# A two-layer block on one core: where the values and the gate of the second layer are projected

## The diff under test

At the end of layer 0 only queries and keys are projected, in two pairs of PSUM banks that alternate by group. The silu of the last group stands ahead of the copies of queries 1 and of the high part of group 2 in ScalarE's order. Values and gate are projected in layer 1 between the two slot passes: behind each of the score sums 6 to 13 stands one piece (one group of the values, then of the gate; three matmuls), and ScalarE copies it out behind its copy of that sum. The store and the return loads of the values move there too, and the two waits for their return at the start of the score products go away; the wait now stands ahead of the first value product.

```diff
-                            for j in range(4):
-                                if n > 0:
-                                    pe.wait_ge(qv_out if j % 2 == 0 else kg_out, 2 * n - 1 + j // 2)
-                                nc.tensor.matmul(pj(j), wh1[:, j, :], xh[:, sl], start=True, stop=False)
-                                nc.tensor.matmul(pj(j), wh1[:, j, :], xl[:, sl], start=False, stop=False)
-                                nc.tensor.matmul(pj(j), wl1[:, j, :], xh[:, sl], start=False, stop=True).then_inc(qkv_ready, 1)
+                            for j in range(2):
+                                if n > 1:
+                                    pe.wait_ge(q_taken if j == 0 else k_taken, n - 1)
+                                bank = pj(2 * (n % 2) + j)
+                                nc.tensor.matmul(bank, wh1[:, j, :], xh[:, sl], start=True, stop=False)
+                                nc.tensor.matmul(bank, wh1[:, j, :], xl[:, sl], start=False, stop=False)
+                                nc.tensor.matmul(bank, wl1[:, j, :], xh[:, sl], start=False, stop=True).then_inc(qk_ready, 1)
...
                         take_q(0)
                         take_xh(1)
-                        take_v(0)
                         scale_first(3)
+                        silu_of(3)
                         take_q(1)
                         take_xh(2)
-                        silu_of(3)
-                        take_v(1)
                         take_q(2)
                         take_xh(3)
-                        take_v(2)
                         take_q(3)
-                        take_v(3)
...
                         take_k(0)
                         take_xl(1)
-                        take_g(0)
                         norm1_of(2)
...
                         take_k(1)
                         take_xl(2)
-                        take_g(1)
                         norm1_of(3)
                         take_k(2)
                         take_xl(3)
-                        take_g(2)
                         take_k(3)
-                        take_g(3)
...
+                        sp.wait_ge(v_taken, GROUPS)
+                        sp.dma_start(v_d.rearrange("h d b n -> (h d) (b n)"), spare).then_inc(stored_v, 16)
+                        sp.wait_ge(stored_v, 16)
+                        for b in range(BATCH):
+                            sp.dma_start(vv[b * HEADS:(b + 1) * HEADS, :, :], v_d[:, :, b, :]).then_inc(v_back, 16)
...
-                        pool.wait_ge(v_back, 16 * BATCH)
...
+                            pool.wait_ge(v_back, 16 * BATCH) if t == 0 else None
...
+                        def take_projected(i):
+                            j, n = divmod(i, GROUPS)
+                            act.wait_ge(vg_ready, i + 1)
+                            dst, bias = ((spare, COL["b1v"]), (gate[:, :], COL["bgate"]))[j]
+                            nc.scalar.activation(dst[:, n * BANK:(n + 1) * BANK], acc_p[:, i & 1, :], ACT.Identity,
+                                                 bias=cols[:, bias:bias + 1]).then_inc(v_taken if j == 0 else g_taken, 1)
...
-                        take_sums(NO - 4)
+                        for s in range(4, NO):
+                            take_sums(1)
+                            take_projected(s - 6) if 0 <= s - 6 < 2 * GROUPS else None
...
+                        act.wait_ge(stored_v, 16)
                         y_copy(0, 0)
...
-                        dve.wait_ge(v_back, 16 * BATCH)
...
-                        score_sums(4, NO)
+                        def project(i):
+
+                            j, n = divmod(i, GROUPS)
+                            sl = slice(n * BANK, (n + 1) * BANK)
+                            pe.wait_ge(bT_out, 2)
+                            if i >= 2:
+                                pe.wait_ge(v_taken if i - 2 < GROUPS else g_taken, divmod(i - 2, GROUPS)[1] + 1)
+                            nc.tensor.matmul(acc_p[:, i & 1, :], wh1[:, 2 + j, :], xh[:, sl], start=True, stop=False)
+                            nc.tensor.matmul(acc_p[:, i & 1, :], wh1[:, 2 + j, :], xl[:, sl], start=False, stop=False)
+                            nc.tensor.matmul(acc_p[:, i & 1, :], wl1[:, 2 + j, :], xh[:, sl], start=False, stop=True).then_inc(vg_ready, 1)
+
+                        for s in range(4, NO):
+                            score_sums(s, s + 1)
+                            project(s - 6) if 0 <= s - 6 < 2 * GROUPS else None
```

More of the change, by code:

```diff
@@ L213, in layer0_block @@
                 y_stored, y_got = [sem(f"y_stored_{n}") for n in range(Y_SLOTS)], [sem(f"y_got_{g}") for g in range(GROUPS)]
-                (scaled, silu1, mixed, x1_ready, var1_ready, rstd1_ready, normed1, x1T_ready, xh_ready, xl_ready, qkv_ready, qv_out, kg_out) = map(sem, (
-                    "scaled", "silu1", "mixed", "x1_ready", "var1_ready", "rstd1_ready", "normed1", "x1T_ready", "xh_ready", "xl_ready", "qkv_ready", "qv_out", "kg_out"))
+                (scaled, silu1, mixed, x1_ready, var1_ready, rstd1_ready, normed1, x1T_ready, xh_ready, xl_ready, qk_ready, q_taken, k_taken) = map(sem, (
+                    "scaled", "silu1", "mixed", "x1_ready", "var1_ready", "rstd1_ready", "normed1", "x1T_ready", "xh_ready", "xl_ready", "qk_ready", "q_taken", "k_taken"))
                 (x_turned, xjT_ready, wj_ready, gu_ready, sg_ready, fu_ready, y_ready, y_out) = map(sem, (
@@ L260, in _ @@
                         sp.dma_start(rows[96:99, :], pbd).then_inc(phib_back, 16)
-                        sp.wait_ge(qv_out, 2 * GROUPS)
-                        sp.dma_start(v_d.rearrange("h d b n -> (h d) (b n)"), vT).then_inc(stored_v, 16)
                         sp.wait_ge(phib_back, 64)
@@ L621, in take_q @@
                         def take_q(n):
[L622 to L627, removed]
+                            act.wait_ge(qk_ready, 2 * n + 1)
+                            nc.scalar.activation(qkT[:, 0, n * BANK:(n + 1) * BANK], pj(2 * (n % 2)), ACT.Identity, bias=bqs[:, 0:1], scale=SCALE1).then_inc(q_taken, 1)
                         attend_out(1)
@@ L872, in take_k @@
                         def take_k(n):
[L873 to L878, removed]
+                            dve.wait_ge(qk_ready, 2 * n + 2)
+                            nc.vector.tensor_scalar(qkT[:, 1, n * BANK:(n + 1) * BANK], pj(2 * (n % 2) + 1), cols[:, COL["b1k"]:COL["b1k"] + 1], None, ALU.add).then_inc(k_taken, 1)
                         attend_max(1)
@@ L984, in layer1_block @@
                 (lgb_ready, exb, sum_ready, fours_ready, twos_ready, sum2_ready, den_ready, inv_ready, ct, yb_ready, yb_out, pv_prod, pv_add, bias_logs, bias_ready, den_sum, inv_c_ready,
-                 att_ready, att_back, gated, proj, silu2, fin, out_stored, wout_loaded) = map(sem, (
+                 att_ready, att_back, gated, proj, silu2, fin, out_stored, v_taken, g_taken, vg_ready, wout_loaded) = map(sem, (
                     "lgb_ready", "exb", "sum_ready", "fours_ready", "twos_ready", "sum2_ready", "den_ready", "inv_ready", "ct", "yb_ready", "yb_out", "pv_prod", "pv_add", "bias_logs", "bias_ready", "den_sum", "inv_c_ready",
-                    "att_ready", "att_back", "gated", "proj", "silu2", "fin", "out_stored", "wout_loaded"))
+                    "att_ready", "att_back", "gated", "proj", "silu2", "fin", "out_stored", "v_taken", "g_taken", "vg_ready", "wout_loaded"))
                 group_of = lambda buf, g: buf[:, GT * g:GT * g + GT, :]
@@ L1016, in _ @@
                     def _(sp):
-                        sp.wait_ge(stored_v, 16)
-                        for b in range(BATCH):
-                            sp.dma_start(vv[b * HEADS:(b + 1) * HEADS, :, :], v_d[:, :, b, :]).then_inc(v_back, 16)
                         sp.dma_start(ew[:, :, :], a["expert_w"].rearrange("n d h -> d n h")).then_inc(ew_loaded, 16)
```

## The computation

```python
# end of layer 0
x = x + s * silu(g)                       # s: attention, g: routed experts
xn = layernorm(x)
# layer 1, attention: 16 heads of 8 features, 16 offsets below 256
q, k, v = split(xn @ w_qkv + b_qkv)
scores[.., i] = sum_d(q * shift(k, off_i)) * scale + pos_bias[i]
attn = softmax(scores)
out = sum_i attn[.., i] * shift(v, off_i)
s = (out * sigmoid(xn @ w_gate + b_gate)) @ w_out + b_out
# layer 1, ffn: 64 experts of 32 slots
logits = xn @ phi.T + phi_b
X = softmax over slots (logits).T @ xn    # first pass over logits
Y = tanh(layernorm(X)) @ expert_w + expert_b
g = softmax over experts (logits) @ Y     # second pass over logits
x = x + s * silu(g)
```

## Where the time went without the edit

| what | value |
|---|---|
| median of three runs | 519.76 us |
| the profiled execution's own time | 519.51 us |
| its span in the profile | 517.8 us |
| PE busy | 433.8 us, 84% |
| DVE busy | 394.8 us, 76% |
| POOL busy | 328.9 us, 64% |
| ACT busy | 240.4 us, 46% |

### Profiler output for the unedited kernel

One profiled execution on the slowest core, in us unless ns is written; L12 is line 12 of the kernel. 1 busy time (PEld: TensorE's weight loads), 2 busy tenths in 40 slices (PEclk: granted clock), 3 DMA queues, 4 the chain that ended last, 5 costly groups with the idle time before them and its releaser, 6 DMA issues.

```text
span 517.8 us, 8837 instructions
## 1 busy us (share of the span) xinstructions
PE 433.8 (84%) x2976; PEld 332.5 (64%) x2984; DVE 394.8 (76%) x687; ACT 240.4 (46%) x535; POOL 328.9 (64%) x241
## 2 busy tenths in 40 slices
PE   2967998978565567999999978669989999899995
PEld 2957897877453344555555534434878899798975
DVE  6484677552877649999999986979678678689884
ACT  1145566537752266666666656612623223223620
POOL 5407764526771059999999995200597898998400
PEclk9998999998976799999999999796989999899998
DMA  7813332311210069800000000000000000000042
GB/s 214 262 36 103 87 83 71 65 40 46 55 48 20 0 148 255 166 0 0 0 0 0 0 1 1 1 13 1 0 2 1 1 1 0 0 1 2 1 163 81
DMA packets 26601, 25.49 MB, mean 49 GB/s; under 512 B 3539, under 2 KB 22483, under 8 KB 26182
## 3 DMA queue, kind: packets, MB, share of 16 engines
q1 hardware_dynamic: 24294, 20.39, 14.8%
q0 software_dynamic: 2272, 4.66, 3.9%
HBM read 18.27 MB, written 6.76 MB: 48 GB/s over the span
## 4 chain that ended last, share of the span: by engine, by line
POOL 30%; PE 16%; DVE 10%; issue 6%; ACT 1%; POOLq 0%; DVEq 0%
POOL l_Z L1059 11%; POOL l_Z L1055 9%; POOL prod L1091 4%; PE l_banks L1480 3%; DVE l_banks L1302 2%; POOL l_ew L1080 2%; PE l_banks L1449 2%; PE l_banks L1452 2%; PE l_banks L1450 2%; PE l_banks L1451 2%; PE l_banks L1471 1%; PE l_banks L1521 1%; DVE prod L1252 1%; POOL l_ew L1082 1%; POOL qkT L1099 1%
## 5 line engine op out<-in xcount | busy, mean ns | idle before, releaser
L1382 PE MATMUL l_banks<-l_Z,l_xs 128*128 128x512 f32 x128 | 63.2, 616 | 7.2 <-POOL l_Z L1059 7.0
L1091 POOL TENSOR_TENSOR prod<-sc,l_v 128x2048 f32<-128x2048 f32 (+15 forms) x16 | 59.7, 3754 | 6.2 <-ACT sc L1199 3.1
L1055 POOL TENSOR_TENSOR l_Z<-l_Z,l_am 128x1024 f32<-128x1024 f32 x32 | 61.3, 1916 | 3.5 <-DVE g_ffn L1225 3.1
L1059 POOL TENSOR_TENSOR l_Z<-l_Z,l_sr 128x1024 f32<-128x1024 f32 x32 | 61.4, 1920 | 1.5 <-DVE l_sr L1231 1.5
L323 POOL DMA_INDIRECT l_xg<-l_x_d,l_source x39 | 38.1, 978 | 37.7 <-DVE l_source L737 17.2
L462 PE MATMUL l_lg<-l_xT,l_wj 128*128 128x128 f32 x312 | 43.7, 284 | 5.1 <-DVE l_fu L767 3.4
L1449 PE MATMUL l_banks<-xhl,ph 128*128 128x256 f32 (+1 forms) x128 | 47.4, 371 | 0.4 <-ACT l_ew L1188 0.4
L1134 ACT ACTIVATE l_Z<-l_Z 128x1024 f32<-128x1024 f32 x32 | 33.9, 1060 | 26.4 <-POOL l_Z L1055 26.4
L1370 PE MATMUL l_banks<-ph,l_xth 128*128 128x512 f32 x64 | 42.9, 671 | 2.6 <-DVE g_ffn L1225 2.6
L462 PEld LDWEIGHTS l_lg<-l_xT,l_wj 128*128 128x128 f32 x312 | 38.6, 195 | 9.4 <-DVE l_wj L773 6.8
L1127 ACT ACTIVATE l_Z<-l_banks 128x1024 f32<-128x1024 f32 x32 | 32.7, 1023 | 21.2 <-PE l_banks L1373 21.2
(11 more groups left out here) (311 smaller groups left out, 1142.6 us busy)
## 6 DMA issues: line engine op xcount, KB each, us to landing
l_y_d<-l_yo SPq DMA_DIRECT2D x39, 64.0 KB
x_res<-in_x SPq DMA_DIRECT2D x4, 256.0 KB, 3.7
qkT<-in_gating SPq DMA_DIRECT2D x1, 1024.0 KB, 8.0
qkT<-in_up SPq DMA_DIRECT2D x1, 1024.0 KB, 10.4
l_x_d<-xn SPq DMA_DIRECT2D x4, 256.0 KB, 6.6
prod<-in_phiT SPq DMA_DIRECT2D x1, 1024.0 KB, 4.8
a_v_d<-prod SPq DMA_DIRECT2D x1, 1024.0 KB, 3.8
l_v<-a_v_d SPq DMA_DIRECT2D x8, 128.0 KB, 5.0
```

The costliest lines, as they stand in the source:

```text
L1055: nc.gpsimd.tensor_tensor(zhalf(v), zhalf(v), over_slots(am, v), ALU.subtract).then_inc(zs, 1)
L1059: nc.gpsimd.tensor_tensor(zhalf(v), zhalf(v), over_slots(sr, v), ALU.mult).then_inc(dn, 1)
L1091: nc.gpsimd.tensor_tensor(prod[:, k, :, off:], sc[:, t:t + 1, off:].broadcast_to([P, HD, SEQ - off]), vv[:, :, 0:SEQ - off], ALU.mult).the ...
L1382: last = nc.tensor.matmul(acc_p[:, n, :], xs[:, k, :], Z[:, k, n * BANK:(n + 1) * BANK], start=False, stop=True, skip_group_check=True)
```

## Measured

The kernel now needs 1.3% less time.

| kernel | median | runs |
|---|---|---|
| before, run beside it | 519.85 us | 518.55 to 520.20, 4 runs |
| with the change | 513.38 us | 511.03 to 514.22, 4 runs |

The ratio is 0.9873, 95% interval 0.9845 to 0.9901: 6.5 us less by the medians. The profiled execution took 511.03 us, the fastest of the four, and its span is 509.3 us. So the two traces differ by 8.5 us where the medians differ by 6.5.

A forecast was written before the change was run, and what follows sets the result against it. The prediction took one chain through the engines, not any engine's load, to set the time at layer 0's end. Border gain 6.9 us less 1.2 us for the pieces gave 5.7 us: 519.8 to about 514.1 us, range 512.0 to 517.2.

The forecast's parts named there:

- its mechanisms at the border and between the passes: End of layer 0: earlier silu and halved projections shorten the chain; between passes VectorE sets the pace, most pieces fill gaps.
- 6.9 us for the border: End of layer 0: silu moved ahead and projections of groups 2 and 3 halved bring layer 1 6.9 us earlier.
- The silu ahead of the copies: End of layer 0, ScalarE's order: VectorE's 3.89 us wait goes, so the last residual starts about 3.9 us earlier.
- Half of group 2's projection: End of layer 0, TensorE before the last transposition: half of 4.5 us for twelve matmuls goes, 2.2 us.
- Half of group 3's projection: End of layer 0, until VectorE's last copy: half of 3.1 us is 1.5 us, counted as 0.8 us.
- the fear: Group 3's projection: TensorE may then still run at group 2's rate, leaving 0.8 us of the 1.5 us.
- The pieces between the passes: Between slot passes: 24 added matmuls mostly fall into TensorE's gaps, but the second pass is pushed back; charged 1.2 us.
- The strongest way to the other side: Score sums: TensorE at slow rate becomes the bound, eight pieces cost 9 us, time about 522 us; chance of slower 0.06.

## Review

### Why the prediction held, and which of its terms were off

The main cause of the 6.5 us (519.85 to 513.38 us, ratio 0.9873) is the shorter chain through the engines at the end of layer 0: in the traces the stretch from VectorE's last mixing to layer 1 went from 19.96 to 13.73 us, and another 0.66 us fell away ahead of it. That is 6.9 us, which the first slot pass only passed on (130.13 and 130.12 us); the work put in between the passes took 0.8 us of it. In the traces of two kernels that differ from the changed one only behind the border it took 13.88 and 14.76 us, so its gain, with the 0.66 us, was between 5.9 and 6.9 us. The forecast was 514.1 us, and its mechanisms at the border and between the passes were seen. But its terms were not all of the right size, and some of the errors cancelled: that it had 6.9 us for the border too is in part luck.

**The silu ahead of the copies, forecast at 3.9 us.** The forecast took the whole wait of 3.89 us that VectorE showed before its last residual add. The wait fell to 0.70 us, so it gave 3.2 us: a silu that starts at once still takes 0.63 us, and VectorE has to wait that out. The missing 0.7 us came from a place that the sum left out: a copy of the gate no longer stands ahead of the last mixing on VectorE (0.66 us). The cause is shown by the kernel before with the silu moved and nothing else, 516.62 us against 519.33. ScalarE works through its program in order, and in the kernel before the silu started at 168.35 us, right behind the copy at 167.85 us that had waited for TensorE, though the silu's input was there at 165.11:

```profile
167.85 0.60 ACT L619 ACTIVATE xhl<-l_lg 128x512 fp32r<-128x512 f32 x1 [3.04 <-PE l_lg L489]
168.35 0.62 ACT L615 ACTIVATE g_ffn<-g_ffn 128x512 f32<-128x512 f32 x1
```

The Trainium skill, "TensorE: Matmul & The Clock Gate", Part 1, says that the queues of ScalarE and VectorE are strictly first in, first out; this trace agrees, by those three times.

**Half of group 2's projection, forecast at 2.2 us.** It gave 1.8 us (4.53 to 2.73 us), less 0.17 us for a transposition that ran slower (0.77 us against 0.60). The forecast halved a time that was not all at one rate: the twelve matmuls began at 1.2 GHz and ended at 2.4, and the half that was taken out had the fast ones in it. The view by stretch of the kernel before (columns: stretch, its length, busy us of PE, PEld, DVE, ACT and POOL, granted clock, DMA share, GB/s) shows the two:

```profile
173.25:176.80 3.55, 3.55 (x8) 2.84 (x9) 2.21 (x6) 0.69 (x1) 0.00 (x0) 0.50 0.00 0
176.83:177.80 0.97, 0.97 (x6) 0.74 (x5) 0.14 (x1) 0.00 (x0) 0.00 (x0) 0.98 0.00 0
```

**Half of group 3's projection, forecast at 0.8 us.** It gave 1.4 us (3.10 to 1.71 us). The forecast let TensorE run at the mean rate of group 2's twelve, 0.38 us each; in this trace it had risen to 2.4 GHz by then, and the six matmuls ran 0.23 us apart. But the fear was sound: with the silu in its old place and the projections moved, the same six ran at 1.2 GHz, 0.43 us apart (2.97 us to VectorE's last copy), and so they did in the kernel that leaves out the pieces between the passes, whose program is the same up to there (2.96 us). Then halving them gives 0.1 us. So the term was worth 0.1 or 1.4 us, by the clock that an execution met, and the forecast's 0.8 lies between.

**The two parts at the border overlap in the traces.** From the last mixing to layer 1 the silu's place alone gave 4.8 us, the moved projections alone 2.4 us, and both 6.2 us, which is 1.0 less than their sum. What overlaps is the wait for the silu: with the projections moved and the silu in its old place VectorE waited 2.94 us in place of 3.89, as the copy in front of the silu came earlier. What the clock gave or took fell on other groups in each of the three traces and about cancels in that sum. The forecast is not touched by the overlap, as it took the wait in full and then the projections. The medians (2.7, 2.9 and 6.5 us) are too coarse to show the overlap, as each of the three has an interval of about 1 us or more to either side.

**What the silu's place does to the clock stays open.** With the silu alone moved, TensorE was idle for 2.54 us in place of 5.43 ahead of group 2 and ran its twelve matmuls in 2.91 us in place of 4.53, an effect that the forecast had no term for. The granted clock was 1.00, which is 2.4 GHz throughout, in the last 13.3 us of the layer there, and 0.62 in the last 13.5 us with the projections moved and the silu in its old place. The Trainium skill, "TensorE: Matmul & The Clock Gate", Part 1, says: "the default state is throttled, and activity releases the throttle." These two traces agree with it, by 1.00 and 0.62, but they do not show that the shorter wait was the cause: with both parts in place the same stretch ran at 0.84 in one execution of the program and at 0.63 in another, and its six matmuls for group 2 ran at 1.2 GHz behind 3.40 us of idle time (2.73 us).

**The pieces between the passes, forecast at 1.2 us.** They cost 0.82 us: the stretch from score sum 4 to the second pass takes 22.59 us with the eight pieces and 21.77 without, in a kernel that leaves them out. VectorE set the pace there (its products kept TensorE waiting for 3.5 us), as the forecast said. The charge was 0.4 us too high. What the forecast did not have is the clock: it stood at 0.92 in that stretch in both traces with the pieces, and at 0.76, 0.76 and 0.84 in the three without, and one sum's sixteen matmuls took 0.99 us in place of 1.78. How much of the low cost is due to that is not shown; without the pieces the stretch took 21.8 us at a clock of 0.76 and of 0.84 alike. The strongest way to the other side, 9 us in full at the low rate, did not come. With every piece computed twice the stretch grew by only 1.93 us more, at a clock of 1.00, and TensorE was then busy for 24.35 of 24.5 us: that is where the room ends.

**What stays open.** The profiled execution was 2.4 us faster than the median of its kernel. Its trace has two gains beside those above, 0.74 us ahead of score sum 4 and 0.97 us in the second pass. The other traces repeat them in part. Ahead of score sum 4 the four kernels with the projections moved took 23.92 to 24.41 us, the two with all of them in layer 0 took 24.66 and 24.86. The second pass took 156.3 us in three of those four, and 157.2 and 157.3 us in the two; but with every piece computed twice it took 157.5. A stretch of 15 us that starts 79.5 us after the start of the pass goes with it: it ran at a granted clock of 1.00 in the three and of 0.89 in the others. So the second pass may have gained about 1 us that the forecast did not have; by what, no run shows.

### What to carry to other kernels

Look at which instruction stands in front of the late one in its own engine's order: a piece of work that waits for another engine, put ahead of one that is ready, cost 3.2 us here, and moving one line gave it back. Work that nobody needs yet can go where its engine waits for another one, but count that room from the trace (24 matmuls cost 0.8 us, 24 more cost 1.9). And when matmuls are taken off a chain, ask at which clock those that stay will run, and look at more than one trace: the last six matmuls here took 1.71 us to the end of their chain at 2.4 GHz and 2.96 us at 1.2, in two executions of one program.

### What the runs showed of the hardware that was not expected

In one and the same part of the program the granted clock can differ by a factor of nearly two from run to run: 0.53 against 1.00 in the first 6 us of layer 1, in two kernels that do not differ there. The pass behind it, which GpSimd paces, took 3.0 us longer. Its pipeline starts with TensorE's first logits: GpSimd's first subtraction came 8.88 us after ScalarE's first instruction in place of 7.24, which is 1.6 us of the 3.0, and the first four matmuls of the slot inputs took 3.53 us in place of 1.98.

More matmuls between the passes went with a higher clock there: 0.76 to 0.84 without the pieces, 0.92 with them and 1.00 with each done twice. The added matmuls cost well below their own length: 0.82 us for the first 24, and 1.93 us for the next 24, which are 5.6 us of work.
